# Projections of the twice normalised rows: three float32r passes on split operands in place of one float32 product, with the split and the order of work that goes with it

## The chip, the cores and the metric

One core of one Trainium2 chip runs the whole program in one launch. The metric is the device time of the launch in microseconds. Engines are called PE (TensorE, with PEld for its weight loads), DVE (VectorE), ACT (ScalarE), POOL (GpSimd) and SP (SyncE, which issues most transfers here).

## The reference, cut to what matters

Two layers run on 16 sequences of 256 tokens of width 128. Each layer adds an attention branch and a mixture-of-experts branch to the rows x. Both branches normalise; since the attention branch gets rows that are normalised already, its own normalisation makes them "twice normalised" (called z below; y is once normalised).

```
# layer 0: y = layernorm(x); attention gets y and normalises again
xn  = (y - mean) * rsqrt(var + eps) * ln_g + ln_b        # z0
qkv = xn @ w_qkv.T                                       # qk: 512 columns (queries = keys), v: 512 columns
q, k = rotary(qk);  windowed softmax(q k^T) v;  @ w_out.T
# feed-forward of layer 0: 8 routed experts (top 2, computed densely) and a shared one
h1 = gelu(y @ rw1[e] + rb1[e]);  out += weight[e] * (h1 @ rw2[e] + rb2[e])
# layer 1: gated attention on z1
uv = silu(z1 @ uv_w.T + uv_b);  u, v, base = split(uv)   # 256, 256, 128 columns
k  = relu(q k^T / sqrt(S) + bias)^2;  out = (u * (k v)) @ o_w.T + o_b
# feed-forward of layer 1: 32 routed experts (top 8, dense, 16 pairs) and a shared one
```

## The kernel before

The 16 sequences are taken two at a time, so there are 8 steps s of 512 tokens (4 tiles of 128). Columns are kept with the 128 features on the partitions and the 512 tokens along the free axis. Every engine has its own program, written out by hand; an engine works strictly in the order of its program, and the engines meet only through semaphores. `w.wait_ge(*EVENT.at(s, i))` waits until an event has come for the i-th time in step s, and `.then_inc(*EVENT.one)` raises it.

Each step has three parts. `attention(s)` turns probabilities and weighs values for 8 units (pairs of heads times sequences). `experts0(s)` runs the nine up and down projections of layer 0 and puts between them the projections of the next step n = s + 1. `experts1(s)` runs layer 1's experts of step s - 1 and puts between them layer 1's attention of step s. Step 1 has `experts0_and_chain1` in place of `experts0`, since layer 1 starts there, and the last step projects nothing.

PSUM has 8 banks of 512 columns. `take(k)` makes PE wait until bank k is free, by the event that `freed[k]` names. The products that the change touches are these, all with the columns `zc` of z:

- `project(n, p, k)` (L481): four per step, 128 outputs by 512 tokens, float32, into the banks 2, 3, 6, 2. What follows is the rotary embedding: `rope_in` on DVE (L1310: a shuffle and two multiplications, L1316 to L1318), `rope_turn` on POOL (L1775: two multiplications, L1780 and L1782), `rope_out` on DVE (L1321: two additions, L1327 and L1329). The bank is free with `ROPED`, which the last addition (L1329) raises.
- `values(n, t, k)` (L489): four per step, 128 tokens by 512 outputs, float32, banks 3, 3, 2, 3. `values(n, 2, 2)` takes bank 2 and so waits for the rotary embedding of the fourth projection.
- `uv(s, c, i, k)` (L643): three per step by 512 tokens, and `v1(s, h, k)` (L651): two calls with two products of 256 columns each.

`zc` comes from a transpose on PE (`turn_z0`, `turn_z1`, L456) and one ACT instruction with scale and bias (L950). The experts' up products (`long_product`, L460) are already made of three float32r passes: high weights by high columns, high by low, low by high. Their weights are split on POOL in step 0 (`split`, L1825) and their columns by ACT (high, L946) and DVE (low, L1302, L1307).

In `experts0` POOL has three kinds of work (L1860): `rope_turn(n, p)`, `normalise(s, p)` (L1785: attention output times the inverse denominators, which a transfer puts into `wide` and the event `DEN_WIDE` announces; all four are needed by `attention_out`, L602) and `add0(s, e)` (L1790: adds expert e's share, which `weigh0(s, e)` of DVE, L1404, has weighed; `weigh0(s, e)` waits for `add0(s, e - 1)`).

## Time and profile before

| | us |
|---|---|
| median of 3 runs | 1027.35 (1027.15 to 1031.48) |
| the profiled execution | 1027.42 |
| its span in the profile | 1026.1 |
| PE busy | 990.7 (97%) |
| DVE busy | 656.5 (64%) |
| ACT busy | 506.6 (49%) |
| POOL busy | 428.5 (42%) |

A float32 product shows as two records on PE, a float32r pass as one. Ends of matmuls are modelled, so the distance from start to start in a row of back-to-back products tells the pace, not the duration. The first record after a float32 product starts early in the model and lasts longer by as much. A busy share is a mean over the whole program and says nothing about a short stretch in which an engine is late.

### The profile page before, as it was taken

The page shows a single profiled execution, that of the slowest core. Times are in us where ns is not written, and L with a number is a line of the kernel's source. Part 1 is how long each engine was busy: PE and PEld are TensorE (multiplying, and loading weights), DVE is VectorE, ACT ScalarE, POOL GpSimd, SP SyncE. Part 2 cuts the span into 40 slices and gives each one's busy share as a digit, 9 for nine tenths or more (in the row PEclk, how much of TensorE's full clock was granted, in tenths as well). Part 3 has the DMA queues.
Part 4 walks back from the last instruction along what each step waited for, and adds up shares of the span by engine and source line. Part 5 has one row for each costly group of instructions (what it writes and reads, how often), then busy time and mean ns, then how long its engine had stood idle before and what let it go on. Part 6 is the DMA issues. An engine that isn't in the chain of part 4 may idle for free.

```text
span 1026.1 us, 13382 instructions
## 1 busy us (share of the span) xinstructions
PE 990.7 (97%) x4440; PEld 619.8 (60%) x4440; DVE 656.5 (64%) x1553; ACT 506.6 (49%) x1193; POOL 428.5 (42%) x339
## 2 busy tenths in 40 slices
PE   5999999999999999999999999999999999999998
PEld 2655555675656756566555666556665566656655
DVE  4956758586664876658766577656776466724933
ACT  3654663625645266452664536545464544645222
POOL 4865337550084402753036520465206541044333
PEclk9999999999999999999999999999999999999999
DMA  7150310610423004220232302232023220243061
GB/s 269 33 144 1 115 42 1 136 42 11 125 65 92 22 25 114 72 82 21 70 89 73 82 1 94 66 92 63 7 88 86 65 60 11 85 105 82 22 154 33
DMA packets 34564, 72.78 MB, mean 71 GB/s; under 512 B 4544, under 2 KB 5312, under 8 KB 34112
## 3 DMA queue, kind: packets, MB, share of 16 engines
q1 hardware_dynamic: 33072, 69.03, 24.5%
q10 hardware_dynamic: 1424, 2.90, 0.8%
q8 instruction: 35, 0.57, 0.2%
q14 instruction: 33, 0.27, 0.1%
HBM read 69.04 MB, written 2.88 MB: 70 GB/s over the span
## 4 chain that ended last, share of the span: by engine, by line
PE 90%; DVE 5%; issue 2%; ACT 2%; DMA 0%; POOL 0%; DVEq 0%; ACTq 0%; POOLq 0%
PE ps L598 12%; PE ps L701 12%; PE ps L461 9%; PE ps L463 9%; PE ps L462 9%; PE ps L510 6%; PE ps L523 5%; PE ps L535 5%; PE ps L676 3%; PE ps L606 3%; PE ps L485 3%; PE ps L492 2%; PE ps L647 2%; PE ps L456 1%; PE ps L655 1%
## 5 line engine op out<-in xcount | busy, mean ns | idle before, releaser
L1102 ACT ACTIVATE wide<-ps 128x512 f32<-128x512 f32 x136 | 81.1, 596 | 220.2 <-PE ps L463 219.7
L1031 ACT ACTIVATE pw<-ps,w_cols 128x512 f32<-128x512 f32 x144 | 98.6, 687 | 110.0 <-PE ps L463 108.5
L1798 POOL TENSOR_TENSOR atc<-atc,wide 128x512 f32<-128x512 f32 x64 | 82.0, 1283 | 148.2 <-DVE atc L1544 148.2
L991 ACT ACTIVATE pw<-ps,nmax 128x256 f32<-128x256 f32 x256 | 118.1, 471 | 47.5 <-DVE nmax L1338 47.4
L598 PE MATMUL ps<-pw,w_w 128*128 128x512 f32 x288 | 136.1, 595 | 0.0
L1780 POOL TENSOR_TENSOR kr<-qks,w_rope 128x512 f32<-128x512 f32 x32 | 43.5, 1361 | 193.4 <-DVE qks L1316 193.4
L1349 DVE COPY pt<-ps 128x512 f32<-128x512 f32 x128 | 85.5, 681 | 29.6 <-PE ps L523 28.6
L1338 DVE TENSOR_REDUCE nmax<-ps 128x4 f32<-128x1024 f32 (+1 forms) x80 | 79.2, 1007 | 31.9 <-PE ps L510 31.9
L1415 DVE SCALAR_TENSOR_TENSOR pt<-ps,w_cols,wb 128x512 f32<-128x512 f32 x64 | 47.7, 746 | 77.6 <-PE ps L598 52.2
L461 PE MATMUL ps<-yc,eg 128*128 128x512 f32 x128 | 96.6, 755 | 0.0
L523 PE MATMUL ps<-ident,pw 128*128 128x128 f32 x512 | 82.3, 283 | 13.3 <-DVE pt L1349 8.4
L598 PEld LDWEIGHTS ps<-pw,w_w 128*128 128x128 f32 x288 | 54.2, 191 | 56.5 <-issue 54.4
L1792 POOL TENSOR_TENSOR pt<-pt 128x512 f32<-128x512 f32 x48 | 64.1, 1335 | 57.3 <-DVE pt L1415 57.3
L523 PEld LDWEIGHTS ps<-ident,pw 128*128 128x128 f32 x512 | 54.9, 141 | 52.3 <-issue 31.1
L1798 POOL TENSOR_TENSOR pt<-pt,wide 128x512 f32<-128x512 f32 x48 | 61.6, 1284 | 55.6 <-DVE pt L1544 54.5
L461 PE MATMUL ps<-yc,w 128*128 128x512 f32 x144 | 81.6, 566 | 2.4 <-ACT pw L1031 2.4
L1544 DVE TENSOR_TENSOR pt<-ps,wb 128x512 f32<-128x512 f32 x64 | 44.1, 688 | 56.9 <-PE ps L463 55.2
L510 PE MATMUL ps<-kr,qr 64*128 64x256 f32 x512 | 72.6, 402 | 0.8 <-DVE qr L1329 0.8
L535 PE MATMUL ps<-pt,vr 128*64 128x256 f32 x512 | 69.4, 392 | 0.0
L1544 DVE TENSOR_TENSOR atc<-ps,wb 128x512 f32<-128x512 f32 x64 | 43.8, 686 | 37.4 <-PE ps L463 30.5
L701 PE MATMUL ps<-atc,w_ed 128*128 128x512 f32 x128 | 66.6, 602 | 0.4 <-POOL atc L1798 0.4
L701 PE MATMUL ps<-pt,w_ed 128*128 128x512 f32 x128 | 65.9, 599 | 0.0
(204 smaller groups left out, 2063.7 us busy)
## 6 DMA issues: line engine op xcount, KB each, us to landing
wb<-scratch SPq DMA_DIRECT2D x128, 256.0 KB, 4.0
wb<-scratch SPq DMA_DIRECT2D x32, 512.0 KB, 5.3
wide<-scratch SPq DMA_DIRECT2D x16, 512.0 KB, 5.9
xin<-in_x SPq DMA_DIRECT2D x8, 256.0 KB, 2.8
out<-wide SPq DMA_DIRECT2D x8, 256.0 KB, 2.1
w_w<-in_w ACTq DMA_DIRECT2D x1, 1152.0 KB, 11.3
wb<-in_w SPq DMA_DIRECT2D x1, 1152.0 KB, 11.9
w_ed<-in_ed SPq DMA_DIRECT2D x1, 1024.0 KB, 16.9
```

Source lines behind the costliest of these rows:

```text
L461: pe.matmul(bank(k), high, moving[:, 0, :], start=True, stop=False)
L462: pe.matmul(bank(k), high, moving[:, 1, :], start=False, stop=False)
L463: return pe.matmul(bank(k), low, moving[:, 0, :], start=False, stop=True)
L510: m = pe.matmul(ps[:, b, qt * SEQ:(qt + 1) * SEQ], qr[rows, p, q0:q0 + P], kr[rows, p, g * SEQ:(g + 1) * SEQ], start=False, stop=True, ski ...
L523: m = pe.transpose(bank(k)[:, j * P:(j + 1) * P], pw[:, u % 2, 2 * par + qt, kt * P:(kt + 1) * P], ident[:, :])
L535: m = pe.matmul(bank(b)[64 * par:64 * par + 64, 0:SEQ], vr[:, 2 * g + kt, 2 * p + par, :], pt[:, u % 2, 4 * par + 2 * kt:4 * par + 2 * kt ...
L598: pe.matmul(bank(k), w2[:, e, c, :], hid[:, n % 4, :], start=c == 0, stop=c == 1 and e < E0).then_inc(*DOWN0.one)
L701: pe.matmul(bank(ACC), sd[:, :] if c < 0 else ed[:, c, :], hh[(c + 1) % len(hh)], start=c < 0, stop=c == CH1 - 1).then_inc(*DOWN.one)
L991: m = act.activation(pw[:, u % 2, j, :], ps[:, score_bank(u, par), qt * SEQ:(qt + 1) * SEQ], ACT.Exp, bias=nmax[:, u % 3, j:j + 1], scale= ...
L1031: act.activation(hid[:, n % 4, :], bank(UPS0[n % 2]), ACT.Gelu, bias=cols[:, C_B1 + 2 * e + c:C_B1 + 2 * e + c + 1], scale=1.0).then_inc(* ...
L1544: dve.tensor_tensor(hh[h], bank(k), wb[:, c % (2 * RING), :], ALU.mult).then_inc(*HH_WEIGHED.one)
L1798: pool.tensor_tensor(hh[h], hh[h], sgl[:, (c + 1) % 3, :], ALU.mult).then_inc(*HH_POOL.one)
```

## The change

The three weights `wqk`, `wv` and `uvw` are loaded into `wide` (free at that time) and split into a high and a low part: `wqk` on DVE before step 0, `wv` on POOL before step 0, `uvw` on POOL in step 0 after the experts' weights w1. `zc` gets two halves. ACT writes the high half and, with a second instruction, the scaled value back into the bank; DVE subtracts into the low half (`z0_low`, `z1_low`). Each of the products becomes three passes. The first two passes of `project` need the high half only; the third also waits for the low half. In `experts1`, `turn_z1` on PE goes ahead of `up1(x, 4)`, `z1_cols` on ACT ahead of `silu(x, 4)` and `y1_rows` behind it. In `experts0`, POOL's `normalise` goes forward.

```diff
-        wqk = weight("wqk", [P, HEADS * DH])
-        wv = weight("wv", [P, HEADS * DH])
+        wide = sb("wide", [P, PAIRS, TOK])
+        wqk_whole, wv_whole = wide[:, 0, :], wide[:, 1, :]
+        uvw_whole = wide[:, 2:4, :].rearrange("p a t -> p (a t)")[:, 0:5 * P]
...
+        wqk, wv = sb("wqk", [P, 2, HEADS * DH], F32R), sb("wv", [P, 2, HEADS * DH], F32R)
+        uvw = sb("uvw", [P, 2, 5 * P], F32R)
...
-        zc = sb("zc", [P, TOK])
+        zc = sb("zc", [P, 2, TOK], F32R)
...
@@ SP, denominators(s), ahead of the transfer into wide
+                w.wait_ge(*UVW_SPLIT.at(0))
...
             def project(s, p, k):
-                w.wait_ge(LOADED["wqk"], 16)
-                w.wait_ge(*Z0_COLS.at(s))
+                w.wait_ge(*WQK_SPLIT.at(0))
+                w.wait_ge(*Z0_HIGH.at(s))
                 take(k)
-                pe.matmul(bank(k), wqk[:, p * P:(p + 1) * P], zc[:, :],
-                          start=True, stop=True).then_inc(*PROJECTED.one)
+                for part in range(2):
+                    pe.matmul(bank(k), wqk[:, part, p * P:(p + 1) * P], zc[:, 0, :], start=part == 0, stop=False)
+                w.wait_ge(*Z0_LOW.at(s))
+                pe.matmul(bank(k), wqk[:, 0, p * P:(p + 1) * P], zc[:, 1, :],
+                          start=False, stop=True).then_inc(*PROJECTED.one)
...
             def v1(s, h, k):
...
-                    m = pe.matmul(bank(k)[:, t * GE:(t + 1) * GE], zc[:, tt * P:(tt + 1) * P],
-                                  uvw[:, 3 * P:5 * P], start=True, stop=True)
+                    half, rows = bank(k)[:, t * GE:(t + 1) * GE], slice(tt * P, (tt + 1) * P)
+                    pe.matmul(half, zc[:, 0, rows], uvw[:, 0, 3 * P:5 * P], start=True, stop=False)
+                    pe.matmul(half, zc[:, 0, rows], uvw[:, 1, 3 * P:5 * P], start=False, stop=False)
+                    m = pe.matmul(half, zc[:, 1, rows], uvw[:, 0, 3 * P:5 * P], start=False, stop=True)
...
@@ ACT
-            def affine_cols(dst, k, g, b, done):
+            def affine_cols(k, g, b, high, done):
+
                 w.wait_ge(LOADED["cols"], 16)
-                act.activation(dst[:, :], bank(k), ACT.Identity, bias=cols[:, b:b + 1],
-                               scale=cols[:, g:g + 1]).then_inc(*done.one)
+                for dst, e in ((zc[:, 0, :], high), (bank(k), done)):
+                    act.activation(dst, bank(k), ACT.Identity, bias=cols[:, b:b + 1],
+                                   scale=cols[:, g:g + 1]).then_inc(*e.one)
...
@@ DVE
+            def z0_low(s, k):
+                w.wait_ge(*Z0_COLS.at(s))
+                dve.tensor_tensor(zc[:, 1, :], bank(k), zc[:, 0, :].bitcast(F32), ALU.subtract).then_inc(*Z0_LOW.one)
...
@@ DVE experts0(s): ahead of weigh0(s, 0); in experts1: z1_low(s, 6) ahead of weighted(x, 4)
+                if more:
+                    z0_low(n, 3)
                 weigh0(s, 0)
...
@@ POOL attention(0)
                     for i in range(3):
                         split_w1(i)
+                    split_uvw()
                     for n in range(3):
                         split_staged(n)
```

`values` and `uv` change as `project` does, except that `uv` waits for the low half at once. On POOL, this is the second half of `experts0` in step 2, from the third `rope_turn` on: `kr` and `qr` are the two multiplications of a `rope_turn`, `atc` is a `normalise`, `pt` an `add0`. Before:

```order
L1780 TENSOR_TENSOR kr<-qks,w_rope0 128x512
L1782 TENSOR_TENSOR qr<-qks,w_rope0 128x512
L1788 TENSOR_TENSOR atc<-atc,wide 128x512
L1792 TENSOR_TENSOR pt<-pt 128x512
L1780 TENSOR_TENSOR kr<-qks,w_rope0 128x512
L1782 TENSOR_TENSOR qr<-qks,w_rope0 128x512
L1788 TENSOR_TENSOR atc<-atc,wide 128x512
L1792 TENSOR_TENSOR pt<-pt 128x512
L1788 TENSOR_TENSOR atc<-atc,wide 128x512
L1792 TENSOR_TENSOR pt<-pt 128x512 x2
```

After, the same stretch:

```order
L1820 TENSOR_TENSOR kr<-qks,w_rope0 128x512
L1822 TENSOR_TENSOR qr<-qks,w_rope0 128x512
L1828 TENSOR_TENSOR atc<-atc,wide 128x512
L1832 TENSOR_TENSOR pt<-pt 128x512
L1828 TENSOR_TENSOR atc<-atc,wide 128x512
L1820 TENSOR_TENSOR kr<-qks,w_rope0 128x512
L1822 TENSOR_TENSOR qr<-qks,w_rope0 128x512
L1832 TENSOR_TENSOR pt<-pt 128x512 x3
```

The third `normalise` and the fourth stand ahead of the fourth `rope_turn` now, where two `atc` rows stood behind it; from the start of the first `rope_turn` to the start of the fourth there are 13 instructions instead of 11. On PE, in `experts0` of step 2, the stretch from `values(n, 1, 3)` to `attention_out` reads before:

```order
L492 MATMUL ps<-w_wv,zc 128x512 x2
L598 MATMUL ps<-pw,w_w2 128x512 x2
L492 MATMUL ps<-w_wv,zc 128x512
L606 MATMUL ps<-atc,w_wo0 128x512 x4
```

and after:

```order
L503 MATMUL ps<-wv,zc 128x512 x2
L504 MATMUL ps<-wv,zc 128x512
L503 MATMUL ps<-wv,zc 128x512 x2
L504 MATMUL ps<-wv,zc 128x512
L610 MATMUL ps<-pw,w_w2 128x512 x2
L503 MATMUL ps<-wv,zc 128x512 x2
L504 MATMUL ps<-wv,zc 128x512
L618 MATMUL ps<-atc,w_wo0 128x512 x4
```

Here the places are the same; each product (two records on the chip) has become three passes, and the second triple is `values(n, 2, 2)`, which takes bank 2.

## Rows read from the trace of the kernel before

**Rows 1.** The page: busy time of PE, and the chain that ended last.
```profile
PE 990.7 (97%) x4440; PEld 619.8 (60%) x4440; DVE 656.5 (64%) x1553; ACT 506.6 (49%) x1193; POOL 428.5 (42%) x339
...
PE 90%; DVE 5%; issue 2%; ACT 2%; DMA 0%; POOL 0%; DVEq 0%; ACTq 0%; POOLq 0%
```

**Rows 2.** Timeline of PE, step 4: start, duration, engine, line, tiles, records.
```profile
526.36 0.40 PE L463 MATMUL ps<-yc,w 128*128 128x512 f32 x1
...
527.29 1.02 PE L485 MATMUL ps<-zc,w_wqk 128*128 128x512 f32 x2
528.15 1.88 PE L598 MATMUL ps<-pw,w_w 128*128 128x512 f32 x4
...
547.62 2.04 PE L492 MATMUL ps<-w_wv,zc 128*128 128x512 f32 x4
549.49 1.88 PE L598 MATMUL ps<-pw,w_w 128*128 128x512 f32 x4
...
583.19 1.02 PE L655 MATMUL ps<-w_uvw,zc 128*128 128x256 f32 x4
584.05 0.97 PE L630 MATMUL ps<-w_gw,pw 128*128 128x32 f32 x8
```

**Rows 3.** Same view: two bf16 passes of 256 columns, and what follows.
```profile
606.72 0.39 PE L501 MATMUL ps<-mask,short_ident 128*128 128x256 bf16 x2
607.05 1.13 PE L510 MATMUL ps<-kr,qr 64*128 64x256 f32 x8
```

**Rows 4.** The line L1329 alone: who waited for it (us, times), all steps.
```profile
  PEld ps L492: 3.9, 6
```

**Rows 5.** Timeline of POOL in experts0 of step 4.
```profile
529.16 1.28 POOL L1780 TENSOR_TENSOR kr<-qks,w_rope 128x512 f32<-128x512 f32 x1 [34.51 <-DVE qks L1316]
530.40 1.30 POOL L1782 TENSOR_TENSOR qr<-qks,w_rope 128x512 f32<-128x512 f32 x1
...
533.58 1.28 POOL L1780 TENSOR_TENSOR kr<-qks,w_rope 128x512 f32<-128x512 f32 x1 [0.66 <-DVE qks L1316]
...
544.83 1.27 POOL L1780 TENSOR_TENSOR kr<-qks,w_rope 128x512 f32<-128x512 f32 x1
```

**Rows 6.** Timeline of DVE, the fourth rotary addition of step 4.
```profile
546.20 1.68 DVE L1327 TENSOR_TENSOR kr<-kr,rtmp 128x512 f32<-128x512 f32 x1 [0.45 <-POOL kr L1780]
547.80 0.68 DVE L1329 TENSOR_TENSOR qr<-ps,qr 128x512 f32<-128x512 f32 x1
```

**Rows 7.** The transfers into wide in step 4, landing at the end of the answer.
```profile
L407 SPq DMA_DIRECT2D wide<-scratch x2: 580/595/610, 522.2 to 522.8; - x2
...
DMA to landing us min/median/max: 5.1/6.0/6.9
```

**Rows 8.** Timeline of PE around an idle stretch of step 1.
```profile
134.09 0.40 PE L463 MATMUL ps<-yc,w 128*128 128x512 f32 x1
136.85 0.50 PE L461 MATMUL ps<-yc,w 128*128 128x512 f32 x1 [2.36 <-ACT pw L1031]
...
143.07 1.88 PE L598 MATMUL ps<-pw,w_w 128*128 128x512 f32 x4
```

**Rows 9.** Busy by stretch: length, PE, PEld, DVE, ACT, POOL, granted clock, DMA.
```profile
136.80:141.00 4.20, 4.15 (x9) 2.75 (x10) 0.11 (x2) 2.77 (x5) 0.00 (x0) 0.59 1.04 230
616.00:620.00 4.00, 2.78 (x24) 2.09 (x24) 3.86 (x7) 2.35 (x11) 1.27 (x1) 1.00 0.17 66
```

**Rows 10.** Timeline of step 0: PE, then POOL, then DVE.
```profile
83.93 1.88 PE L492 MATMUL ps<-w_wv,zc 128*128 128x512 f32 x4
...
80.67 1.28 POOL L1780 TENSOR_TENSOR kr<-qks,w_rope 128x512 f32<-128x512 f32 x1
...
83.67 0.68 DVE L1329 TENSOR_TENSOR qr<-ps,qr 128x512 f32<-128x512 f32 x1
```

**Rows 11.** Timeline of SP in step 0 and of ACT in step 4.
```profile
61.49 1.32 SPq L407 DMA_DIRECT2D wide<-scratch  x2
...
524.52 0.77 ACT L950 ACTIVATE zc<-ps,w_cols 128x512 f32<-128x512 f32 x1
```

More of the change, by code:

```diff
@@ L108, in two_layers @@
         cols = weight("cols", [P, COLS])
-        wqk = weight("wqk", [P, HEADS * DH])
-        wv = weight("wv", [P, HEADS * DH])
+        wide = sb("wide", [P, PAIRS, TOK])
+        wqk_whole, wv_whole = wide[:, 0, :], wide[:, 1, :]
+        uvw_whole = wide[:, 2:4, :].rearrange("p a t -> p (a t)")[:, 0:5 * P]
+        for name, whole in (("wqk", wqk_whole), ("wv", wv_whole), ("uvw", uvw_whole)):
+            weights[name] = (whole, A[name])
         rope0 = weight("rope0", [P, 4, SEQ])
@@ L122, in two_layers @@
         gb = weight("gb", [P, E1], A["gb"].partition_broadcast(P))
-        uvw = weight("uvw", [P, 5 * P])
         vb = weight("vb", [P, GE], A["vb"].partition_broadcast(P))
@@ L174, in two_layers @@
         rden = sb("rden", [P, TILES, HEADS])
-        wide = sb("wide", [P, PAIRS, TOK])
         atc = sb("atc", [P, 4, TOK])
@@ L271, in two_layers @@
             "y0_turned", "z0_turned", "y1_turned", "z1_turned"))
-        Y0_HIGH, Y0_LOW, Y1_COLS, Y1_HIGH, Y1_LOW, Z0_COLS, Z1_COLS = (event(n) for n in (
-            "y0_high", "y0_low", "y1_cols", "y1_high", "y1_low", "z0_cols", "z1_cols"))
+        Y0_HIGH, Y0_LOW, Y1_COLS, Y1_HIGH, Y1_LOW = (event(n) for n in (
+            "y0_high", "y0_low", "y1_cols", "y1_high", "y1_low"))
+        Z0_HIGH, Z0_COLS, Z0_LOW, Z1_HIGH, Z1_COLS, Z1_LOW = (event(n) for n in (
+            "z0_high", "z0_cols", "z0_low", "z1_high", "z1_cols", "z1_low"))
+        WQK_SPLIT, WV_SPLIT, UVW_SPLIT = event("wqk_split"), event("wv_split"), event("uvw_split")
         PROJECTED, SWAPPED, STRAIGHT, TURNED_K, TURNED_Q, ROPED_K, ROPED = (event(n, PAIRS) for n in (
@@ L643, in uv @@
             def uv(s, c, i, k):
-                w.wait_ge(LOADED["uvw"], 16)
-                w.wait_ge(*Z1_COLS.at(s))
+                w.wait_ge(*UVW_SPLIT.at(0))
+                w.wait_ge(*Z1_LOW.at(s))
                 take(k)
-                pe.matmul(bank(k), uvw[:, c * P:(c + 1) * P], zc[:, :],
-                          start=True, stop=True).then_inc(*UV.one)
+                for part in range(2):
+                    pe.matmul(bank(k), uvw[:, part, c * P:(c + 1) * P], zc[:, 0, :], start=part == 0, stop=False)
+                pe.matmul(bank(k), uvw[:, 0, c * P:(c + 1) * P], zc[:, 1, :],
+                          start=False, stop=True).then_inc(*UV.one)
                 freed[k] = UV_SILU.at(s, i)
@@ L1215, in experts1 @@
                     logits0_copy(n, 2)
+                z1_cols(s, 6)
+                silu(x, 4)
                 y1_rows(s)
-                silu(x, 4)
-                z1_cols(s, 6)
                 silu(x, 5)
@@ L1303, in y0_low, with z1_low, split_wqk @@
                                   ALU.subtract).then_inc(*Y0_LOW.one)
+            def z0_low(s, k):
+                w.wait_ge(*Z0_COLS.at(s))
+                dve.tensor_tensor(zc[:, 1, :], bank(k), zc[:, 0, :].bitcast(F32), ALU.subtract).then_inc(*Z0_LOW.one)
+            def z1_low(s, k):
+                w.wait_ge(*Z1_COLS.at(s))
+                dve.tensor_tensor(zc[:, 1, :], bank(k), zc[:, 0, :].bitcast(F32), ALU.subtract).then_inc(*Z1_LOW.one)
+            def split_wqk():
+                w.wait_ge(LOADED["wqk"], 16)
+                own(dve.tensor_copy(wqk[:, 0, :], wqk_whole))
+                dve.tensor_tensor(wqk[:, 1, :], wqk_whole, wqk[:, 0, :].bitcast(F32),
+                                  ALU.subtract).then_inc(*WQK_SPLIT.one)
             def y1_low(s):
@@ L1584, in attention @@
                         variance0(1)
+                    if u == 4 and second:
+                        z1_low(0, score_bank(4, 1))
                     if u == 6 and second:
@@ L1650, in experts0_and_chain1 @@
                 route1_mask(x)
+                z0_low(n, 6)
                 weigh0(s, 3)
@@ L1729, in dve_program @@
             shifts(0, 0)
+            split_wqk()
+            z0_low(0, 6)
             rope_in(0, 0, 2)
@@ L1827, in split, with split_wv, split_uvw @@
                 split_low(low, whole, high)
+            def split_wv():
+                w.wait_ge(LOADED["wv"], 16)
+                own(pool.tensor_copy(wv[:, 0, :], wv_whole))
+                pool.tensor_tensor(wv[:, 1, :], wv_whole, wv[:, 0, :].bitcast(F32),
+                                   ALU.subtract).then_inc(*WV_SPLIT.one)
+            def split_uvw():
+                w.wait_ge(LOADED["uvw"], 16)
+                own(pool.tensor_copy(uvw[:, 0, :], uvw_whole))
+                pool.tensor_tensor(uvw[:, 1, :], uvw_whole, uvw[:, 0, :].bitcast(F32),
+                                   ALU.subtract).then_inc(*UVW_SPLIT.one)
             def split_w1(i):
@@ L1863, in experts0 @@
                     rope_turn(n, 0)
+                normalise(s, 0)
                 add0(s, 1)
@@ L1866, in experts0 @@
                     rope_turn(n, 1)
-                normalise(s, 0)
+                normalise(s, 1)
                 add0(s, 2)
@@ L1870, in experts0 @@
                     rope_turn(n, 2)
-                normalise(s, 1)
+                normalise(s, 2)
                 add0(s, 3)
+                normalise(s, 3)
                 if more:
                     rope_turn(n, 3)
-                normalise(s, 2)
                 add0(s, 4)
-                normalise(s, 3)
                 add0(s, 5)
@@ L1923, in pool_program @@
             power(0, 0)
+            split_wv()
             rope_turn(0, 0)
```

19 lines of the change are left out of this document (11 added, 8 removed).

## Prediction

> **What bounds the kernel now.** I read the page first: PE is busy for 97% of the span and makes 90% of the chain that ended last [rows 1]. So microseconds taken from PE come off the time, as long as nothing that PE waits for becomes late. Then I read PE's timeline through one whole step (step 4; steps 2 to 6 repeat it) for the pace of each product, and last the timelines of POOL, DVE and SP for what PE waits for: the reader should look for places where an engine that is busy 42% of the time is nevertheless late for one stretch. There is such a place. PE's weight load for `values` is held up six times by DVE's addition L1329, 3.9 us in all [rows 4]: the third `values` call needs bank 2, which the rotary embedding of the fourth projection frees. In step 4 that wait costs PE little: two `values` calls take 549.49 - 547.62 = 1.87 us against 2 x 0.86 [rows 2], so 0.15 us. But its slack is gone already, and the change works on both sides of it.
>
> **The passes.** A float32 product of 512 columns takes 528.15 - 527.29 = 0.86 us, and four float32r passes take 527.29 - 526.36 = 0.93 us, 0.233 each [rows 2]. Three passes are 0.70, so a product gains 0.16 us. There are 4 `project`, 4 `values` and 3 `uv` in each of 8 steps, 88 products: 88 x 0.16 = 14.1 us. A product of 256 columns in `v1` takes (584.05 - 583.19) / 2 = 0.43 us [rows 2]. No float32r pass of 256 columns is in the trace. Its lower bound is half of a two-pass float32 record, 0.86 / 8 = 0.108 us [rows 2]; its upper bound is the bf16 pass of that width with its own weight load, (607.05 - 606.72) / 2 = 0.165 us [rows 3]. Three passes are then 0.32 to 0.50 us; I take 0.127 each (the lower bound with the 0.02 that a 512 column pass has over half a float32 record, 0.233 against 0.215), 0.38, a gain of 0.05. With 32 such products that is 1.6 us, bounds +3.5 and -2.1. Hidden by nothing and delayed by nothing, the passes are worth 15.7 us.
>
> The Trainium skill ("TensorE: Matmul & The Clock Gate", section "Back-to-back issue gap") gives 518 cycles for 512 columns, 0.216 us. By that the passes of 512 columns would gain (0.86 - 0.648) x 88 = 18.7 us instead of 14.1. The row says 0.233, and I go by the row.
>
> **The split of the columns.** ACT writes `zc` in 0.77 us, starting at 524.52 in step 4 [rows 11], spaced some 0.65. The second instruction adds as much, so the scaled bank is there at about 525.8, and DVE's `z0_low` (as L1329, 0.68 us [rows 6]) ends at about 526.6. The third pass of the first projection would start at 527.29 + 0.47 = 527.76 [rows 2], so the split is hidden by PE's second pair of up products, with a microsecond to spare. In `experts1` both transpose and columns go ahead, and `uv` comes some 3 us of PE work later; hidden too. In step 1's attention, where the first `z1_cols` stands between two exponentials, ACT's extra 0.65 us delays PE by as much and eats the gain of step 0's `uv` and `v1` (3 x 0.16 + 4 x 0.05). The weight splits of `wqk` (DVE) and `wv` (POOL) fall into the wait for the first rows; zero. That of `uvw` is in the way only in step 0 (below).
>
> **The order on POOL.** This is the term that decides. In step 4 POOL starts the first `rope_turn` at 529.16 and the fourth at 544.83, with one gap of 0.66 us [rows 5]. The 11 instructions between take 15.67 - 0.66 = 15.0 us: 11 x 1.24 (the spacing 530.40 - 529.16) plus 3 x 0.45, since POOL's instruction takes longer when DVE adds in SBUF at the same time. After the change there are 13: 13 x 1.24 + 3 x 0.45 = 17.5 us, and what they wait for is ready (the second shuffle is at about 533.1, while POOL reaches it at 534.0). The inverse denominators land at 522.8 + 6.9 = 529.7 at the latest [rows 7], ahead of the first `normalise` at 531.5. POOL starts 0.16 earlier, at 529.0 (the first projection is three passes). So the fourth `rope_turn` starts at 546.5 instead of 544.83, 1.7 us later. DVE's two additions follow it: they started 1.4 us and 3.0 us after it and end 3.6 us after it [rows 5, 6]. Bank 2 is free at about 550.3 instead of 548.6.
>
> PE comes to it earlier: 548.48 (547.62 + 0.86) less 6 x 0.16 = 547.5. The wait grows from 0.15 to 2.8 us. PE is 1.7 us behind the kernel before when it starts this `values` call; that call and the next gain 0.32, `uv` 0.48, `v1` 0.2. Steps 2 to 6 come out 0.7 us longer each, 3.5 in all, instead of 1.96 shorter.
>
> **Step 0.** The same order, but the bank was ready in time: 83.67 + 0.6 against 83.93 + 0.86 [rows 10]. The transfer into `wide` is issued from 61.49 on, second half at about 62.2 [rows 11], and lands by 62.2 + 6.9 = 69.1 [rows 7]. `split_uvw` (some 2.4 us of POOL, by the spacing of one split, 1.93 us for 512 columns, times 640 / 512) pushes the other splits, the transfers that wait for them, and through the transfer queues the denominators, by an estimated 1.4 us, to 70.5. POOL would reach `normalise` at 67.8 and stands there for 2.7 us. From it 11 instructions, 15.0 us, lead to the fourth `rope_turn`: 85.5 instead of 80.67 [rows 10]. Bank 2 comes at about 89.1, PE starts the call 4.3 us later than before (84.79), less 0.32: +4.0 us. If the denominators come at 69.1, +2.6.
>
> **Steps 1 and 7.** Step 1's POOL order is as before; its 8 products, 3 `uv` and `v1` gain 1.3 + 0.7, and a spacing of 0.1 in the bank 3 chain is lost: -1.9. Step 7 projects nothing: -0.7.
>
> **The clock.** After a wait of 2.36 us in step 1 PE's passes went at about half pace [rows 8]; the granted clock is 0.59 over 4.2 us there, that is, mostly the lower level (1.2 GHz), and 1.00 where the wait is about 1.2 us (step 4's end) [rows 9]. From 136.85 to 143.07, 12 passes and one down product took 6.2 us instead of 12 x 0.233 + 4 x 0.43 = 4.5: 1.7 us. A wait of 2.8 us in five steps lies above the one that brought the clock down; but one row is no rule, so I take three of five, and step 0's (about 5 us) for sure: 4 x 1.7 = 6.8.
>
> **Sum.** Against the profiled execution of 1027.42 us (span 1026.1, and 0.07 from the median of 1027.35): +4.0 (step 0) - 1.9 (step 1) + 3.5 (steps 2 to 6) - 0.7 (step 7) + 6.8 (clock) = +11.7, so **1039 us**.
>
> **Rivals.** (1) *The gain arrives in full*, 1027.4 - 15.7 = 1012 us. It needs bank 2 free at 547.5 in step 4, so a fourth `rope_turn` at 543.7 or before, earlier than today (544.83), with two more instructions ahead of it. For it speaks only that PE is 97% busy and POOL 42%. A milder form is that POOL or DVE gets through faster than its rows say, or that the wait stays as it is: 6 steps keep the bank time of before, PE then gains only what lies behind it (1.0 us a step) and step 1's and 7's 2.6: 1027.4 - 8.6 = 1019. The point from which the case turns is a delay of 1.0 us in bank 2: below it steps 2 to 6 gain. (2) *The wait grows, but the clock stays up* in steps 2 to 6: 1039 - 5.1 = 1034. For it: the trace has only one wait of that length, and the stretches of 1.2 us never brought the clock down. (3) *The clock falls in all six*: 1042. (4) *The new wait moves elsewhere*: with `normalise` early, `attention_out` no longer waits (today its weight load just does), which is worth 0.2 a step, and `add0(s, 4)` to `add0(s, 6)` come later; they would reach PE if the last came after `attention_out`'s end, but by my count it ends at 554.9 against 556.9. Worth nothing either way.
>
> **How the numbers follow.** The wait grows and the clock falls in some or all steps (1035.5 to 1044): 0.5. The wait grows and the clock stays (1031 to 1035.5): 0.2. The bank is late by less than reckoned, some mixture (1020 to 1031): 0.15. Gain in full or nearly (below 1020): 0.12. Something worse, such as a second late transfer in every step: 0.03. The range of 1020 to 1044 leaves out about 0.15. About 0.5% is what a measurement of this kernel can tell from no change, that is 1022.2 to 1032.5: faster 0.15 (the gain in full, and a little of the mixture), same 0.15 (the rest of the mixture and the edge of the second case), slower 0.70. The likeliest case's own range is 1034 to 1043.
>
> **What would show it.** In the profile after: three `values` passes (L503, L504) whose weight load waits some 3 us for DVE's qr addition in steps 0 and 2 to 6; POOL without gaps from the first to the fourth `rope_turn`, 17.5 us long; first `rope_turn` at the same place in the step; passes at 0.233 us; a granted clock under 1 right behind the wait; and steps 2 to 6 each 0.7 to 2.4 us longer than before. The forecast is wrong if PE's waits before `values` stay below 1 us, if POOL reaches the fourth `rope_turn` within 16 us, or if DVE's low half is what the first projection waits for.

## The result, and the profile after

The changed kernel takes 1038.37 us (median of 6 runs, 1035.29 to 1041.19) against 1027.36 beside it on the same chip: 1.0105 of the time before, 95% interval 1.0088 to 1.0122. Its profiled execution took 1037.88 us, span 1036.4. PE is busy for 9 us less than before and the program is 10 us longer. The page says so in two lines, which answer to [rows 1]: busy time down to 981.5 us, and the chain that ended last now runs through POOL for a tenth of the span.

```profile
PE 981.5 (95%) x4560; PEld 637.9 (62%) x4560; DVE 674.9 (65%) x1571; ACT 517.4 (50%) x1209; POOL 434.1 (42%) x343
...
PE 66%; issue 11%; POOL 10%; DVE 8%; ACT 2%; DMA 2%; SPq 0%; POOLq 0%; DVEq 0%; ACTq 0%
```

PE's waits in the changed kernel (us in total, times, longest us). Before, PE itself never waited for a rotary addition ahead of `values`; only its weight load did [rows 4].

```profile
PE ps L503 <- DVE qr L1361: 13.1, 5, 2.6
...
PE ps L535 <- ACT pw L1009: 5.2, 7, 1.2
PE ps L463 <- DVE qr L1361: 4.0, 1, 4.0
...
PE ps L493 <- DVE zc L1325: 0.4, 1, 0.4
```

L503 is the first two passes of `values`, L463 the turn of rows (`turn_y0` in step 0), L493 those of `project`; L1361 is the low rotary addition (L1329 before), L1325 `z0_low`, L1009 an exponential of ACT. The timeline of PE, with the places in the order of the program (start, duration, line, records, idle time ahead of it and its releaser), answers to [rows 2, 10]:

```profile
52.07 0.63 PE L535 MATMUL ps<-ident,pw 128*128 128x128 f32 x4 [0.67 <-ACT pw L1009]
...
84.49 1.02 PE L463 MATMUL ps<-ident,y0r 128*128 128x128 f32 x4 [3.97 <-DVE qr L1361]
...
127.05 0.66 PE L535 MATMUL ps<-ident,pw 128*128 128x128 f32 x4 [1.00 <-ACT pw L1009]
...
430.25 0.72 PE L503 MATMUL ps<-wv,zc 128*128 128x512 f32 x2 [2.63 <-DVE qr L1361]
430.82 0.40 PE L504 MATMUL ps<-wv,zc 128*128 128x512 f32 x1
431.05 1.88 PE L610 MATMUL ps<-pw,w_w 128*128 128x512 f32 x4
...
532.75 0.63 PE L493 MATMUL ps<-zc,wqk 128*128 128x512 f32 x2
533.22 0.39 PE L495 MATMUL ps<-zc,wqk 128*128 128x512 f32 x1
533.45 1.88 PE L610 MATMUL ps<-pw,w_w 128*128 128x512 f32 x4
...
552.66 0.40 PE L504 MATMUL ps<-wv,zc 128*128 128x512 f32 x1
555.68 1.22 PE L503 MATMUL ps<-wv,zc 128*128 128x512 f32 x2 [2.62 <-DVE qr L1361]
556.70 0.63 PE L504 MATMUL ps<-wv,zc 128*128 128x512 f32 x1
557.13 2.83 PE L610 MATMUL ps<-pw,w_w 128*128 128x512 f32 x4
...
591.12 0.28 PE L670 MATMUL ps<-uvw,zc 128*128 128x256 f32 x1
591.24 0.28 PE L671 MATMUL ps<-uvw,zc 128*128 128x256 f32 x1
```

A `project` of three passes takes 533.45 - 532.75 = 0.70 us, as reckoned. The third `values` call waits 2.62 us in step 4. After that wait the same two passes take 556.70 - 555.68 = 1.02 us, and after the equal wait of step 3 they take 0.57. That is the clock, and the stretches show it (length, then PE, PEld, DVE, ACT, POOL, then the granted clock):

```profile
84.00:86.00 2.00, 1.51 (x5) 1.18 (x6) 1.09 (x2) 0.46 (x1) 2.00 (x2) 0.64 0.00 0
...
142.00:146.00 4.00, 3.91 (x8) 2.48 (x9) 0.00 (x0) 2.66 (x6) 0.00 (x0) 0.58 1.02 225
...
431.00:435.00 4.00, 4.00 (x12) 2.09 (x12) 1.33 (x2) 1.91 (x3) 2.38 (x2) 1.00 0.41 125
556.00:558.00 2.00, 2.00 (x5) 1.19 (x5) 0.75 (x1) 0.60 (x1) 1.07 (x2) 0.50 0.00 0
...
808.00:810.00 2.00, 1.86 (x4) 1.46 (x5) 0.83 (x2) 0.21 (x1) 1.07 (x2) 0.55 0.00 0
```

0.50 is the lower level, 1.2 GHz. The clock fell behind the wait in steps 0, 4 and 6, not in 2, 3 and 5. The row at 142 is step 1: there it fell behind a wait of 2.36 us for ACT, as in the kernel before [rows 8, 9], and adds nothing to the difference. POOL, answering to [rows 5], shows why the bank is late; the first two rows are step 0, the last four step 4.

```profile
71.54 1.31 POOL L1828 TENSOR_TENSOR atc<-atc,wide 128x512 f32<-128x512 f32 x1 [2.83 <-DMA wide<-scratch]
...
86.05 1.27 POOL L1820 TENSOR_TENSOR kr<-qks,w_rope 128x512 f32<-128x512 f32 x1
...
534.46 1.28 POOL L1820 TENSOR_TENSOR kr<-qks,w_rope 128x512 f32<-128x512 f32 x1 [34.35 <-DVE qks L1348]
535.70 1.29 POOL L1822 TENSOR_TENSOR qr<-qks,w_rope 128x512 f32<-128x512 f32 x1
536.94 1.29 POOL L1828 TENSOR_TENSOR atc<-atc,wide 128x512 f32<-128x512 f32 x1
...
551.97 1.29 POOL L1820 TENSOR_TENSOR kr<-qks,w_rope 128x512 f32<-128x512 f32 x1
```

From the first `rope_turn` to the fourth POOL runs without a gap, 551.97 - 534.46 = 17.51 us. DVE follows, answering to [rows 6], and frees bank 2 at 555.6:

```profile
553.36 1.67 DVE L1359 TENSOR_TENSOR kr<-kr,rtmp 128x512 f32<-128x512 f32 x1 [1.72 <-POOL kr L1820]
554.95 0.68 DVE L1361 TENSOR_TENSOR qr<-ps,qr 128x512 f32<-128x512 f32 x1
```

A ledger tells where the 10.3 us of the span came from. It takes the start of `attention_out` in each step as a mark, in PE's timelines of both kernels; the numbers are the distances from one mark to the next.

| | to step 0 | 0 to 1 | 1 to 2 | 2 to 3 | 3 to 4 | 4 to 5 | 5 to 6 | 6 to 7 | to the end |
|---|---|---|---|---|---|---|---|---|---|
| before | 88.91 | 88.52 | 125.36 | 124.64 | 124.64 | 124.66 | 124.66 | 117.14 | 107.57 |
| after | 94.26 | 87.90 | 125.87 | 125.43 | 127.02 | 125.44 | 127.07 | 116.37 | 107.04 |
| difference | +5.35 | -0.62 | +0.51 | +0.79 | +2.38 | +0.78 | +2.41 | -0.77 | -0.53 |

The column "3 to 4", for one, holds the wait of step 4, which lies just ahead of that step's mark. Of the distances from step 2 on, the two with a fall of the clock are 1.6 us longer than those without (127.02 - 125.43, 127.07 - 125.44).

### The profile page after: what moved, and what is told of

Read it like the earlier page. It is cut to its first block, busy times and chain, and to the rows that moved or that the text cites. A ratio compares the mean times of both kernels' runs of the same rounds, so it can differ in the third digit from the quotient of the medians.

```text
span 1036.4 us, 13663 instructions
## 1 busy us (share of the span) xinstructions
PE 981.5 (95%) x4560; PEld 637.9 (62%) x4560; DVE 674.9 (65%) x1571; ACT 517.4 (50%) x1209; POOL 434.1 (42%) x343
## 4 chain that ended last, share of the span: by engine, by line
PE 66%; issue 11%; POOL 10%; DVE 8%; ACT 2%; DMA 2%; SPq 0%; POOLq 0%; DVEq 0%; ACTq 0%
PE ps L717 11%; PE ps L468 7%; PE ps L470 6%; PE ps L469 6%; PE ps L522 6%; PE ps L610 5%; PE ps L535 4%; PE ps L547 4%; POOL kr L1820 3%; POOL atc L1828 3%; PE ps L618 3%; PE ps L692 2%; POOL pt L1832 2%; POOL qr L1822 2%; PE ps L681 1%
## 5 line engine op out<-in xcount | busy, mean ns | idle before, releaser
L1009 ACT ACTIVATE pw<-ps,nmax 128x256 f32<-128x256 f32 x256 | 118.3, 471 | 47.4 <-DVE nmax L1370 47.3
L610 PE MATMUL ps<-pw,w_w 128*128 128x512 f32 x288 | 139.5, 608 | 0.0
L535 PE MATMUL ps<-ident,pw 128*128 128x128 f32 x512 | 82.3, 283 | 14.5 <-DVE pt L1381 8.4
L468 PE MATMUL ps<-yc,eg 128*128 128x512 f32 x128 | 94.3, 737 | 0.0
L535 PEld LDWEIGHTS ps<-ident,pw 128*128 128x128 f32 x512 | 54.9, 141 | 53.1 <-issue 30.5
L1832 POOL TENSOR_TENSOR pt<-pt 128x512 f32<-128x512 f32 x48 | 67.4, 1404 | 31.8 <-DVE pt L1447 31.8
L1447 DVE SCALAR_TENSOR_TENSOR pt<-ps,w_cols,wb 128x512 f32<-128x512 f32 x64 | 47.7, 746 | 48.2 <-PE ps L610 35.4
```

Of the source, the lines that this page charges most:

```text
L468: pe.matmul(bank(k), high, moving[:, 0, :], start=True, stop=False)
L535: m = pe.transpose(bank(k)[:, j * P:(j + 1) * P], pw[:, u % 2, 2 * par + qt, kt * P:(kt + 1) * P], ident[:, :])
L610: pe.matmul(bank(k), w2[:, e, c, :], hid[:, n % 4, :], start=c == 0, stop=c == 1 and e < E0).then_inc(*DOWN0.one)
L1009: m = act.activation(pw[:, u % 2, j, :], ps[:, score_bank(u, par), qt * SEQ:(qt + 1) * SEQ], ACT.Exp, bias=nmax[:, u % 3, j:j + 1], scale= ...
L1832: pool.tensor_tensor(acc0, acc0, out0, ALU.add).then_inc(*ADDED0.one)
```

## Experiments

**1. Only the order on POOL, undone.**

```diff
@@ POOL, experts0(s): the changed kernel, with the order of before
                 if more:
                     rope_turn(n, 0)
-                normalise(s, 0)
                 add0(s, 1)
                 if more:
                     rope_turn(n, 1)
-                normalise(s, 1)
+                normalise(s, 0)
                 add0(s, 2)
...
```

> The changed kernel with POOL's order of experts0 as it was before; everything else of the change stays. Theory (POOL's order makes bank 2 late): the wait ahead of the third values call shrinks from 2.6 us to about 1.1 us (bank at 548.5, PE there at 547.5 in the clock of the kernel before), the granted clock never falls there, steps 2 to 6 come out 1.2 us shorter than before instead of longer, and the total is 1018 to 1021 us. Rival (the passes or the work of the split cost the time, the order on POOL does not matter): within 3 us of the changed kernel's 1038.

1018.82 us, 0.9917 (0.9899 to 0.9934) of the time before, and so 1.9% below the changed kernel. PE's waits:

```profile
PE ps L503 <- DVE qr L1361: 3.4, 5, 0.7
```

The same passes with the order of before are a gain of 8.6 us. The wait that is left, 0.66 us in step 4, is what the milder form of my first rival described, with 1019 us: the bank comes when it did before, PE comes sooner.

**2. Only the order, without the passes.**

```diff
@@ POOL, experts0(s): the kernel before, float32 products, with the new order
                 if more:
                     rope_turn(n, 0)
+                normalise(s, 0)
                 add0(s, 1)
                 if more:
                     rope_turn(n, 1)
-                normalise(s, 0)
+                normalise(s, 1)
                 add0(s, 2)
...
```

> The kernel before, with only POOL's order of experts0 changed as in the change; float32 products, no split. Theory: the fourth rope_turn starts 1.7 us later, PE waits 1.8 us ahead of the third values call and each of steps 2 to 6 is 1.7 us longer; with step 0 (+2.9) the total is 1036 to 1040 us, and as the wait is below the 2.4 us after which the clock fell once, the clock should stay up. Rival (the split and the passes cost the time): 1027 to 1029 us.

1037.19 us, 1.0093 (1.0073 to 1.0112). PE's waits, and POOL's first and fourth `rope_turn` of step 4:

```profile
PE ps L492 <- DVE qr L1329: 9.0, 6, 1.7
```

```profile
534.28 1.27 POOL L1780 TENSOR_TENSOR kr<-qks,w_rope 128x512 f32<-128x512 f32 x1 [34.52 <-DVE qks L1316]
...
551.71 1.29 POOL L1780 TENSOR_TENSOR kr<-qks,w_rope 128x512 f32<-128x512 f32 x1
```

17.43 us against 15.67 before [rows 5]. PE waits 1.67 to 1.69 us in each of the steps 2 to 6, and behind none of these five waits did the clock fall. The four distances between their marks are 126.43 or 126.44 us, 1.8 more than before. The two edits don't add up: the order costs 9.8 us on float32 products and 19.6 us (1038.4 - 1018.8) on the passes. Faster products bring PE to the same late bank earlier, so the passes earn almost nothing there, and behind the longer waits the clock can fall.

**3. The values in another bank.** The order stays new.

```diff
@@ PE and ACT, experts0(s)
-                    values(n, 2, 2)
+                    values(n, 2, 6 if s else 2)
...
-                    value_rows(n, 2, 2)
+                    value_rows(n, 2, 6 if s else 2)
```

> The changed kernel with one change: the third values call of each step but the first goes into bank 6, whose rotary embedding is done earlier, in place of bank 2. Same POOL order, same passes. Theory: the wait is one for bank 2 and nothing else, so it goes in steps 2 to 6, the clock stays up there, and the passes bring their full 2.0 us a step: 1019 to 1023 us, step 0 still 5 us late. Rival (PE waits for POOL or DVE in another way, and the wait moves to attention_out or to the first up product of layer 1): 1028 us or more, with a wait of 2 us or more elsewhere.

1020.23 us, 0.9929 (0.9913 to 0.9944). No wait is left at L503; POOL is as slow as in the changed kernel, but nobody stands behind the fourth `rope_turn`. Steps 3 to 6 take 122.54 us, 2.1 less than before. Step 0, which keeps bank 2, keeps its wait:

```profile
PE ps L463 <- DVE qr L1361: 3.9, 1, 3.9
```

So in steps 2 to 6 the price of the order is the wait for this one bank, not POOL's time.

**4. The four `rope_turn` first.** The same instructions on POOL, all but one `normalise` behind the fourth `rope_turn`.

```diff
@@ POOL, experts0(s)
-                normalise(s, 0)
                 add0(s, 1)
...
                     rope_turn(n, 1)
-                normalise(s, 1)
+                normalise(s, 0)
                 add0(s, 2)
...
                     rope_turn(n, 2)
-                normalise(s, 2)
                 add0(s, 3)
-                normalise(s, 3)
                 if more:
                     rope_turn(n, 3)
+                normalise(s, 1)
+                normalise(s, 2)
+                normalise(s, 3)
                 add0(s, 4)
```

> The changed kernel with a third order on POOL: all four rope_turn go ahead of the second, third and fourth normalise. Theory: the fourth rope_turn starts 1.2 us earlier than in the kernel before, bank 2 is free when PE comes, and normalise is still in time for attention_out (549.6 against 550.8 in the clock of the kernel before): 1013 to 1017 us, the gain in full. Rival (the last adds come too late and hold up join0 and the up products behind it): 1018 us or more, with a wait of 1 us or more ahead of the first up product of layer 1.

1017.54 us, 0.9901 (0.9884 to 0.9917), a little above the range expected. The wait for bank 2 is gone, and another stands in its place:

```profile
PE ps L468 <- DVE pt L1447: 3.3, 5, 0.7
```

The last `add0` come late, `weigh0` on DVE (L1447) waits for them, and the next part's first up product for that. My fourth rival, that late adds would reach PE, is true of this order, at 0.65 us a step.

**5. Filler passes in the wait.** If the falls of the clock cost what the ledger says, filling the idle stretch must bring it back.

```diff
@@ PE, experts0(s), the changed kernel
                 if more:
                     values(n, 1, 3)
+                    if s:
+                        take(0)
+                        for _ in range(8):
+                            pe.matmul(bank(0), zc[:, 0, 0:P], wv[:, 0, :], start=True, stop=True)
                     values(n, 2, 2)
```

> The changed kernel, with eight extra float32r passes of 512 columns on TensorE (into bank 0, whose content is overwritten later by the next up product) ahead of the third values call in steps 2 to 6. They take 8 x 0.233 = 1.9 us, which is less than the 2.62 us that this call waits for the low qr addition, so they add no work to the path: only the idle stretch shrinks to some 0.7 us. Theory (the drop of TensorE's clock behind the wait costs some 1.7 us in each step in which it happens, here steps 4 and 6 and in other executions other steps): no drop is left in steps 2 to 6, the period of steps 2 to 6 is 125.4 us throughout, mean granted clock over 0.995 in every run, the time 1034 to 1036 with a narrower spread than 1035.3 to 1041.2. Rival (the drops come from something else, for example from the experts' stretch, or a stretch at a low clock costs nothing, because other engines bound it): the time stays at 1038 and the runs spread over 5 us as before.

1037.74 us (1035.72 to 1038.62), 1.0091 (1.0077 to 1.0105): the median isn't where I expected it (1034 to 1036) but where the rival put it; the spread is as expected, 2.9 us instead of 5.9. The timeline of PE in step 4 and the clock behind the wait:

```profile
553.63 2.03 PE L813 MATMUL ps<-wv,zc 128*128 128x512 f32 x8
556.43 0.73 PE L503 MATMUL ps<-wv,zc 128*128 128x512 f32 x2 [0.77 <-DVE qr L1365]
```

```profile
556.00:559.00 3.00, 2.57 (x8) 1.49 (x9) 1.13 (x2) 0.60 (x1) 2.07 (x2) 1.00 0.00 0
```

The distances from step 2's mark to step 6's are 125.45, 125.48, 125.48 and 125.46 us: no fall in any, and the filler itself costs nothing. They are 3.1 us shorter in all than in the changed kernel. Two things outside them take it back in the profiled execution. In step 0 the clock was low somewhat longer (its mean from 82 to 90 is 0.57), and its mark comes 0.7 us later, so that step 7's is 2.41 us earlier. At the end PE waits 3.07 us instead of 0.88 for DVE, which had stood waiting for the last experts' weights, and from step 7's mark to the end it takes 2.2 us more. On SP the load of these weights stands behind a small store of the router's weights, issued at 988.69 here and 991.10 in the changed kernel; the loads follow 3.96 and 1.91 us later.

```profile
988.69 0.43 SPq L385 DMA_DIRECT2D scratch<-wt  x1
992.65 7.53 SPq L396 DMA_DIRECT2D wb<-scratch  x10
```

**6. The old order and bank 6 together.**

```diff
@@ POOL as in experiment 1 (shown in part), PE and ACT as in experiment 3
-                normalise(s, 0)
                 add0(s, 1)
...
-                    values(n, 2, 2)
+                    values(n, 2, 6 if s else 2)
```

> The changed kernel with GpSimd's order of the kernel before AND the third values call (and the scalar engine's copy of its rows) in bank 6 for steps 1 to 7. Either one alone gave 1018.8 and 1020.2. Theory (what is left against the full gain of 15.7 us is the 0.7 us wait per step for bank 2 in the first, 3.4 us in all, and step 0 plus late adds in the second): the wait at L503 is gone, no new one over 0.2 us per step comes, 1015 to 1016.5. Rival (the wait only moves to the next bank in the chain, bank 2 or 3, since GpSimd's fourth rope_turn still sets when the scores' products get their keys and queries): no gain over the first, 1018 to 1019.

The two edits together gave 1017.9 us, 0.9908 (0.9894 to 0.9922), above the 1015 to 1016.5 expected. That is near the rival's number, for another reason than the rival's. The wait at L503 is gone, and no bank takes its place, but attention's output now waits for the last `normalise`:

```profile
PE ps L618 <- POOL atc L1828: 2.8, 5, 0.6
```

So the early `normalise` has a use after all, 0.6 us a step, once PE no longer stands behind the fourth `rope_turn`.

**7. The split of `uvw` later, on top of that.**

```diff
@@ POOL, attention(0)
-                    split_uvw()
-                    for n in range(3):
+                    for n in range(2):
                         split_staged(n)
+                    split_uvw()
+                    split_staged(2)
```

> As the kernel with the old GpSimd order and bank 6, with split_uvw in step 0 behind the first two staged splits instead of ahead of them, where GpSimd stands still for 1.1 us anyway. Theory (in step 0 the split of uvw pushes the staged splits, the SyncE transfers that wait for them and so the denominators: their transfer into wide is issued at 63.84 instead of 61.49 and the first normalise waits 2.83 us): the transfer is issued some 1.2 us earlier, the wait in front of the first normalise shrinks by as much; with the old GpSimd order the fourth rope_turn of step 0 comes about 1.2 us earlier, which TensorE feels only as far as it waits there, so 0 to 1 us off the time. Rival: the delay of the denominators comes from SyncE's own queue of the new weights, and nothing moves.

1017.85 us, 0.9903 (0.989 to 0.9917), the same. SP issues the transfer into `wide` at 62.83, against 63.80 in experiment 6, but the kernel of experiment 11, without this edit, issued it at 62.79. So the microsecond is within what differs from execution to execution, and I can't say that the split's place matters.

**8. `rope_turn` first, bank 6 and the later split.**

```diff
@@ POOL as in experiments 4 and 7 (shown in part), PE and ACT as in experiment 3
+                normalise(s, 1)
+                normalise(s, 2)
+                normalise(s, 3)
                 add0(s, 4)
...
-                    values(n, 2, 2)
+                    values(n, 2, 6 if s else 2)
```

> The rope-first order of GpSimd with bank 6 for the third values call and the split of uvw behind two staged splits. With rope-first alone 1017.5 was measured; its only wait per step was 0.65 us, for the last adds of the experts' shares. Theory (bank 6 takes nothing away there, since that order frees bank 2 in time already; the late adds stay): 1016 to 1017.5, that is not better than the old order with bank 6. Rival (the two edits help each other, the late adds hurt only in combination with the bank wait): 1013 to 1015.

1017.1 us, 0.9896 (0.9881 to 0.9911), as expected no better. The late adds stay (3.4 us in all).

**9. Filler in step 0 as well.**

```diff
@@ PE, experts0(s), on top of experiment 5
                 if s == 0:
+                    take(0)
+                    for _ in range(12):
+                        pe.matmul(bank(0), zc[:, 0, 0:P], wv[:, 0, :], start=True, stop=True)
                     turn_y0(n, 6)
```

> The changed kernel with extra passes in both of the long waits: eight ahead of the third values call in steps 2 to 6, as before, and twelve (2.8 us) in step 0 ahead of the turn of the y columns, where TensorE waits 3.97 us. In the profile of the first filler kernel steps 2 to 6 took 125.45 to 125.48 us each with a granted clock of 1.00, against 125.44 and 127.0 without filler, but step 0 had a low stretch of some 6 us and the last step's weights came 2.1 us later. Theory (each drop costs 1.6 us, and nothing else changes): steps 0 and 2 to 6 keep the clock, attention_out of step 0 starts about 1.6 us earlier than at 94.26, that of step 7 at about 924.5, the median is 1032 to 1034, 4 to 6 us under the changed kernel in the same call. Rival (the drops are a symptom that costs the time of no chain, or the filler's own passes delay the weights or the columns as much as they save): within 1.5 us of the changed kernel.

1038.91 us (1038.8 to 1039.21), 1.0116 (1.0102 to 1.0131). As a test of step 0 it failed, by my own choice of bank: at this place bank 0 still holds an expert's share that DVE weighs later, so the filler didn't fill the wait but lengthened it.

```profile
85.65 4.61 PE L807 MATMUL ps<-wv,zc 128*128 128x512 f32 x12 [5.26 <-DVE pt L1454]
```

It costs 3.9 us at step 0's mark. The median is 1.2 us under the changed kernel's in the same session (experiment 10), where I had expected 4 to 6; the rival's bound was 1.5. For steps 2 to 6 it repeats experiment 5: 125.46, 125.45, 125.45 and 125.46 us, no fall. Its four runs lie within 0.4 us.

**10. The changed kernel again, beside it.** Nothing is edited.

> The changed kernel once more, as the yardstick for the filler kernel beside it on the same chip. 1038.4 with a spread of 1035 to 1041 was measured; the same is expected, with the number of clock drops, and so the clock, differing from execution to execution.

1040.09 us (1034.24 to 1043.53), 1.012 (1.0092 to 1.0148). The profiled execution was the fastest, 1034.24. Its clock fell in steps 3 and 5 this time, and not in step 0, though PE had waited 3.50 us there, nor in step 1, though the wait of 2.36 us was the same:

```profile
83.56 0.63 PE L463 MATMUL ps<-ident,y0r 128*128 128x128 f32 x4 [3.50 <-DVE qr L1361]
84.02 1.88 PE L610 MATMUL ps<-pw,w_w 128*128 128x512 f32 x4
...
88.85 0.74 PE L503 MATMUL ps<-wv,zc 128*128 128x512 f32 x2 [0.84 <-DVE qr L1361]
...
427.06 1.22 PE L503 MATMUL ps<-wv,zc 128*128 128x512 f32 x2 [2.61 <-DVE qr L1361]
428.08 0.63 PE L504 MATMUL ps<-wv,zc 128*128 128x512 f32 x1
```

```profile
142.00:146.00 4.00, 4.00 (x13) 2.28 (x13) 2.35 (x6) 3.99 (x9) 1.47 (x2) 1.00 0.77 154
```

The fall in step 1 has a price too: from step 0's mark to step 1's it is 86.23 us here against 87.90 in the first profile, 1.7 less. In step 0 PE, with its clock up, meets bank 2 before it is free and waits for it a second time, 0.84 us. The marks from step 2 to step 6 are 126.80, 125.41, 127.00 and 125.43 us apart. Together with the first profile: in eight such distances without filler four are 125.4 and four 126.8 to 127.1; in eight with filler all are 125.45 to 125.48. Over the six runs of this kernel the span follows the mean clock: 1032.9 and 1033.2 at 0.997, 1037.9 at 0.992, 1039.2 at 0.990, 1041.7 and 1042.1 at 0.987.

**11. The order by step.** Old order in step 0, where the new one costs 5 us; new order from step 2 on, where it saves the 0.6 us of experiment 6; bank 6 for the third `values` call.

```diff
@@ POOL, experts0(s)
                 if more:
                     rope_turn(n, 0)
-                normalise(s, 0)
+                if s:
+                    normalise(s, 0)
                 add0(s, 1)
                 if more:
                     rope_turn(n, 1)
-                normalise(s, 1)
+                normalise(s, 1 if s else 0)
...
@@ PE, and ACT's copy of its rows likewise
-                    values(n, 2, 2)
+                    values(n, 2, 6 if s else 2)
```

> The changed kernel with GpSimd's order of before in step 0 only, the new order from step 2 on, and the third values call in bank 6 from step 1 on. With bank 6 and the new order a step took 122.54 us, with the old order and bank 6 it took 123.37 (TensorE waits 0.57 us for the last normalise), with the old order and bank 2 it took 123.49; but the new order costs 6.4 us in step 0. Theory (the early normalise is a gain once nobody waits for the fourth rope_turn, and step 0 is where it hurts): attention_out at about 89.0 in step 0 and 904.8 in step 7, 1013 to 1015 us, near the 1012 of the full gain. Rival (step 0's delay is made up for later in the other orders, and what is won in step 0 turns into a wait for the weights or the denominators in step 1 or 2): 1017 to 1019.

1014.12 us (1013.26 to 1015.35), 0.9876 (0.9863 to 0.9888): the fastest of all, and 2.5% below the changed kernel in the same session (1040.09). Its marks lie at 88.85 us in step 0 and 904.62 in step 7, and steps 3 to 6 take 122.54 us each. No wait for a rotary addition is left ahead of `values`; PE's timeline runs through from one call to the next:

```profile
539.81 0.39 PE L504 MATMUL ps<-wv,zc 128*128 128x512 f32 x1
540.03 0.63 PE L503 MATMUL ps<-wv,zc 128*128 128x512 f32 x2
540.50 0.40 PE L504 MATMUL ps<-wv,zc 128*128 128x512 f32 x1
```

Between the two profiled executions (1013.34 against 1027.42) lie 14.1 us, but not all of that is the passes. In the kernel before the clock fell behind the wait of step 1 [rows 8, 9]; here it didn't:

```profile
136.65 0.50 PE L468 MATMUL ps<-yc,w 128*128 128x512 f32 x1 [2.36 <-ACT pw L1049]
...
138.00:142.00 4.00, 4.00 (x14) 2.38 (x13) 2.24 (x6) 3.99 (x9) 1.36 (x2) 1.00 0.82 166
```

That is 1.7 us by experiment 10's distance. The two runs with a mean clock of 0.998, which is that of the profiled execution of the kernel before, took 1014.89 and 1015.35, and the medians of the session are 13.0 apart (1027.09 - 1014.12). So the passes, with order and bank put right, hold some 12 to 13 us, where I had put 15.7. Most of what is missing is missing early: step 0's mark comes only 0.06 us sooner than before, and the distance to step 1's, freed of the fall, is 0.6 us shorter.

## Why the prediction came out as it did

It said 1039 (likeliest case 1034 to 1043), measured were 1038.4 and, in a second session, 1040.1. The sum was +11.7 us, the span grew by 10.3. By its steps:

| term | predicted | measured | from |
|---|---|---|---|
| step 0, without its fall | +4.0 | +4.7 | 5.35 - 0.6, an estimate (below) |
| step 1, step 7 | -1.9, -0.7 | -1.9 in all | -0.62, -0.77, -0.53 |
| steps 2 to 6, without falls | +3.5 | +3.7 | five differences, less 2 x 1.6 |
| falls of the clock | 4 x 1.7 | 0.6 + 2 x 1.6 | three of six |

That the sum came so near is in part luck: the clock's term was 3.0 us too high, and the other three together were 1.6 too low.

**The passes: right for 512 columns, a little off for 256.** 0.70 us a product, as said. The passes of `v1` come 0.12 us apart (591.24 - 591.12), not 0.127: 0.35 us a product and a gain of 0.08 instead of 0.05, 1 us more over the 32 products. By the figure that I had cited from the Trainium skill ("TensorE: Matmul & The Clock Gate", "Back-to-back issue gap") the 512 column passes would by estimate have been worth 18.7 us. By the row they are worth 14.1, and after the change three of them take the row's 0.70 us, not 0.65, so the trace decides for the row.

**The order on POOL: right, and shown.** 17.5 us from first to fourth `rope_turn` was predicted, 17.51 measured; a wait of 2.8 us, and 2.62 measured. Experiments 1 and 2 take the order apart from the passes, and 3 shows that in steps 2 to 6 bank 2 is the point at which it is paid. The condition for the first rival, a fourth `rope_turn` earlier than before, is what experiment 4 brings about, and experiment 1 that of its milder form; experiments 3 and 11 leave it late and take PE away from its bank. A gain came each time, of 7 to 13 us.

**Step 0: the size near, the place wrong.** I put the wait at the third `values` call. It is at `turn_y0(n, 6)`, one place earlier in PE's order: that needs bank 6, which the third rotary embedding frees. The cause is as said: the first `normalise` waits 2.83 us for the denominators (2.7 predicted) and the fourth `rope_turn` starts at 86.05 (85.5). PE meets that lateness at the first bank in the chain, and in this execution the fallen clock then slowed it enough that bank 2 was free when it came; in experiment 10, without a fall, it waited for both. That also says what the fall cost. Here bank 2 was free at about 89.7 (the addition of the fourth embedding starts at 89.01). In experiment 10 PE went on 0.73 us after the start of that addition, and its mark came 3.91 us later (92.76 - 88.85). Without the fall the mark here would by this estimate lie at 89.01 + 0.73 + 3.91 = 93.65, so the fall cost 0.6 us: the rest of it PE would have spent waiting. The marks of the two executions differ by more, 1.5 us, because the denominators came earlier in experiment 10 (a wait of 1.91 us instead of 2.83). That leaves 4.7 for the lateness, 0.7 more than predicted. That the startup is worth nothing was wrong by about as much: the wait for ACT at 52.07, 0.67 us, is new, and PE starts the turn of the denominators at 56.65 instead of 55.79. Of these 0.9 us, 0.3 are there from the first scores on (21.86 instead of 21.56), and in experiment 10 they started at 21.41, so these 0.3 are within what differs from execution to execution.

**Step 1: sum off by 0.7 us.** The mark-to-mark distance fell by 0.62 where my terms give 1.2. ACT's second instruction delays PE as predicted (the wait at L535 is 1.00 us at 127.05, before it was 0.33 at 121.02), and `uv` and `v1` win it back. Most of what I missed is the wait L493 <- DVE zc L1325, 0.4 us: in step 1 the columns are turned into bank 6 and the first projection goes into the same bank (`turn_z0(n, 6)`, `project(n, 0, 6)`), which is free only when DVE has taken the low half out of it, at 166.74. I had worked the split out for step 4, where a microsecond is to spare, and took it for step 1 unread. It is one of the signs that I had named as speaking against the forecast, that the first projection waits for DVE's low half, in one step of seven.

**The clock: right in kind, one fall too many, and one priced too high.** Three more falls than before instead of four. Those of the steps from 2 on cost 1.4 to 1.6 us each (126.80 - 125.41 is the least), that of step 0 some 0.6. So this term is 3.8 us instead of 6.8, and it is the largest error of the sum. In experiment 10 there were two falls in all against the one in step 1 before. My "three of five, and step 0's for sure" is wrong as a rule in both halves: two of five here, two of five in experiment 10, and there none in step 0 behind 3.50 us. With filler the clock fell in none of the eight distances, so the idle stretch is shown as the cause of the falls; behind 1.7 us (experiment 2) there was none in five. That the filler lowers the median was not shown: in both profiled executions something else differed by two microseconds or more. Rival 2, the wait with the clock up, is what steps 2, 3 and 5 did.

## What to carry to other kernels

Before a busy engine is made faster, find the buffer that it nearly waits for (here a weight load held up 3.9 us in six times) and work out when that comes free, counting every instruction that the engine behind it executes first. If the change also reorders that engine, do the sum for each step that differs: the same order cost 5 us in step 0, saved 0.6 us a step later with another bank, and the best kernel uses both. Products done in a way that is worth 12 us can show as a loss of 11 when one queue beside it is put in another order, so the two belong in separate trials.

## What the runs showed that I had not expected

- The clock's fall is not settled by the length of the wait before it: waits of 2.61 to 2.63 us were followed by a fall in some steps and by none in others of the same execution, one of 3.50 us by none, one of 3.97 us by one. The wait of 2.36 us in step 1 is the same in all 13 profiled executions; in 8 the clock fell behind it, in 5 (experiments 3, 4, 6, 10 and 11) it didn't, so profiled times of single executions differ by 1.7 us through this alone. What decides between them stays open.
- The number of falls is a good part of this kernel's spread: 9 us between runs with the waits in it, and 2.1 us in experiment 11, whose mean clock is 0.998 to 1.000.
- A POOL instruction of 1.24 us takes 1.7 when it starts while DVE adds in SBUF, and DVE's addition takes 1.2 to 1.7 us while POOL works, 0.68 when POOL stands still (at 26.28). Both are paid in the chain that frees bank 2, in every kernel here.
- A store of the router's weights took 2 us longer in one execution than in another, and the last step's weight loads stand behind it; it moved the end by as much.
